# Two-layer graph network: fp16 halves of h1 turned in four pieces, s row copied earlier, adjacency quarters spread out

### Which function is being tuned?

```python
h = relu(layernorm(x))                       # x: 4096 x 256 fp32, adj: 4096 x 4096 int32
mask = adj > 0
agg = mask @ h / maximum(mask.sum(1), 1)
x = x + relu(concat([h @ W_self + b_self, agg @ W_nb + b_nb]) @ W_comb + b_comb)
h1 = relu(layernorm(x))
Wh = (h1 @ W).reshape(4096, 4, 64)           # 4 heads
sl, sr = einsum('nhd,hd->nh', Wh, a_l), einsum('nhd,hd->nh', Wh, a_r)
e = where(adj + eye > 0, leaky_relu(sl[:, :, None] + sr.T[None], 0.2), -inf)   # n, head, m
x = x + elu(einsum('nhm,mhd->nhd', softmax(e, axis=2), Wh).reshape(4096, 256))
```

### What was edited?

Four things change. ScalarE writes h1 twice, in fp32 and rounded to fp16 (`h1s`, in a part of `junk` that is free then); VectorE subtracts the two for the low half before the turn. TensorE turns the four fp16 pieces (two halves, two columns of blocks) by matmuls against an fp16 identity, after 12 rows of the next sum where it was 11, and ScalarE copies all 512 columns out of PSUM in one instruction. VectorE makes the low half ahead of its second block of mask bits, where it made it behind that. Between the layers, ScalarE's copy of the s row moves ahead of the first values and signs, and VectorE does `products(0)` and `lows(0)` ahead of `signs(0, 2)`. In the prologue SyncE loads one block of the adjacency matrix in three pairs (two quarters, one, one) where it was one in two pairs.

```diff
@@ -59,7 +59,7 @@
 UP = P // UN
 STORES = 32 * UN
 GD = 2 * D + 2
-TURN = 11
+TURN = 12
 XR = 4
 NCH = NK // CH
 NQ = NK // 2
@@ -105,6 +105,7 @@
         diag = sb("diag", [P, 2 * P], U16)
         ident = sb("ident", [P, P], F32)
         ones = sb("ones", [P, 1], F32)
+        ident16 = sb("ident16", [P, P], F16)
         g = sb("g", [P, NT, GD], F16)
         eps = sb("eps", [P, 1], F32)
 
@@ -192,6 +193,7 @@
         ps_r = ps_x[1]
         ps_s0 = ps_x[0][0:NJ // 2, 0:2 * P]
         s0_row = junk[0:NJ // 2, 0:2 * P * 4].bitcast(F32)
+        h1s = junk[:, 2 * P * 4:2 * P * 4 + 4 * D].bitcast(F16).rearrange("p (h d) -> p h d", h=2)
         ps_mm = ps_x + ps_a
         ps_hT = [ps_h, ps_w]
 
@@ -239,7 +241,7 @@
         norm1_ready = sem("norm1_ready")
         h1_ready = sem("h1_ready")
         h1T_ready = sem("h1T_ready")
-        h1T_high = sem("h1T_high")
+        h1_split = sem("h1_split")
         h1T_copied = sem("h1T_copied")
         wh_mm_ready = sem("wh_mm_ready")
         wh_ready = sem("wh_ready")
@@ -376,8 +378,8 @@
             for k in range(XR, NK):
                 sp.wait_ge(h_ready, k - XR + 1)
                 x_rows(sp, k, (0, 2), x_in)
-                adj_rows(sp, k // 2 - 1, (1, 3) if k % 2 else (0, 2))
-            for n in range(NK // 2 - 1, 2 * NT):
+                adj_rows(sp, (k - 1) // 3, ((0, 2), (1,), (3,))[(k - 1) % 3])
+            for n in range(NK // 3, 2 * NT):
                 adj_rows(sp, n, (0, 2, 1, 3))
 
             sp.wait_ge(s0_out, 16)
@@ -468,6 +470,7 @@
                                         channel_multiplier=1).then_inc(consts, 1)
             pool.wait_ge(consts, 4)
             nc.gpsimd.tensor_copy(diag[:, :].rearrange("p (n e) -> p e n", e=2), diagf).then_inc(consts, 1)
+            nc.gpsimd.tensor_copy(ident16[:, :], ident[:, :]).then_inc(consts, 1)
 
 
             def store_own(k):
@@ -592,11 +595,16 @@
                     last.then_inc(agg_ready, 1)
 
             def turn_h1(t, e):
-                pe.wait_ge(h1_ready, t + 1)
-                if not isinstance(t, int) or t >= 1:
+                pe.wait_ge(h1_split, t + 1)
+                if t >= 1:
                     pe.wait_ge(h1T_copied, t)
-                for c in range(2):
-                    last = nc.tensor.transpose(ps_h[:, c * P:(c + 1) * P], h1[:, e, c * P:(c + 1) * P], ident[:, :])
+                else:
+                    pe.wait_ge(consts, 6)
+                for hp in range(2):
+                    for c in range(2):
+                        last = nc.tensor.matmul(ps_h[:, (2 * hp + c) * P:(2 * hp + c + 1) * P],
+                                                h1s[:, hp, c * P:(c + 1) * P], ident16[:, :], start=True, stop=True,
+                                                skip_group_check=True)
                 last.then_inc(h1T_ready, 1)
 
             def wh_product(t, e):
@@ -735,16 +743,18 @@
                 act.wait_ge(var1_ready, t + 1)
                 nc.scalar.activation(std1[:, :], mv1[:, 1:2], ACT.Sqrt, bias=eps[:, 0:1]).then_inc(std1_ready, 1)
                 act.wait_ge(norm1_ready, t + 1)
-                if t >= 2:
-                    act.wait_ge(h1T_ready, t - 1)
-                nc.scalar.activation(h1[:, e, :], x1[:, e, :], ACT.Relu, bias=shift1[:, 0:1], scale=rstd1[:, 0:1]
+                if t:
+                    act.wait_ge(h1T_ready, t)
+                nc.scalar.activation(h1[:, e, :], x1[:, e, :], ACT.Relu, bias=shift1[:, 0:1], scale=rstd1[:, 0:1])
+                nc.scalar.activation(h1s[:, 0, :], x1[:, e, :], ACT.Relu, bias=shift1[:, 0:1], scale=rstd1[:, 0:1]
                                      ).then_inc(h1_ready, 1)
 
                 nc.scalar.activation(x1[:, e, :], x1[:, e, :], ACT.Copy, bias=-1.0).then_inc(x1m_ready, 1)
 
-            def high_h1T(t, e):
+            def copy_h1T(t, e):
                 act.wait_ge(h1T_ready, t + 1)
-                nc.scalar.activation(h1T[:, e, 0, :], ps_h[:, 0:D], ACT.Copy).then_inc(h1T_high, 1)
+                nc.scalar.activation(h1T[:, e, :, :].rearrange("p h d -> p (h d)"), ps_h[:, :], ACT.Copy
+                                     ).then_inc(h1T_copied, 1)
 
             def copy_wh(t, e, k):
                 act.wait_ge(wh_mm_ready, t + 1)
@@ -757,7 +767,7 @@
             for t in range(NT - 2):
                 norm1(t, t % 2)
                 store_x1(act, t)
-                high_h1T(t, t % 2)
+                copy_h1T(t, t % 2)
                 copy_wh(t, t % 2, t // 2)
                 store_wh(act, t)
                 if t == NJ + 1:
@@ -811,11 +821,11 @@
                                      ACT.Exp).then_inc(exp_ready, 1)
 
             norm1(NT - 2, 0)
-            high_h1T(NT - 2, 0)
+            copy_h1T(NT - 2, 0)
             signs(0, 0)
             copy_wh(NT - 2, 0, NK - 1)
             norm1(NT - 1, 1)
-            high_h1T(NT - 1, 1)
+            copy_h1T(NT - 1, 1)
             nc.scalar.activation(den[:, 0, 0:1], eps[:, :], ACT.Exp)
             copy_wh(NT - 1, 1, NK - 1)
             signs(0, 1, 1)
@@ -824,11 +834,11 @@
             act.wait_ge(dr_ready, 1)
             nc.scalar.activation(fac[:, 0, :, :], dr, ACT.Exp)
             nc.scalar.activation(fac[:, 1, :, :], dr, ACT.Exp, scale=SLOPE).then_inc(fac_ready, 1)
-            value_highs(0)
-            signs(0, 1, 1, True)
             act.wait_ge(sT_ready, 1)
             nc.scalar.activation(s_row.rearrange("q (n e) -> q e n", e=2), ps_s.rearrange("q (e n) -> q e n", e=2), ACT.Copy
                                  ).then_inc(s_row_ready, 1)
+            value_highs(0)
+            signs(0, 1, 1, True)
             value_highs(1)
             signs(0, 2)
             act.wait_ge(expo_ready, 1)
@@ -1031,11 +1041,11 @@
                 nc.vector.scalar_tensor_tensor(shift1[:, :], mv1[:, 0:1], -1.0, rstd1[:, :], ALU.mult, ALU.mult
                                                ).then_inc(norm1_ready, 1)
 
-            def low_h1T(t, e):
-
-                dve.wait_ge(h1T_high, t + 1)
-                nc.vector.tensor_tensor(h1T[:, e, 1, :], ps_h[:, 0:D], h1T[:, e, 0, :], ALU.subtract
-                                        ).then_inc(h1T_copied, 1)
+            def low_h1(t, e):
+
+                dve.wait_ge(h1_ready, t + 1)
+                nc.vector.tensor_tensor(h1s[:, 1, :], h1[:, e, :], h1s[:, 0, :], ALU.subtract
+                                        ).then_inc(h1_split, 1)
 
             def set_self_edges(k):
 
@@ -1063,10 +1073,8 @@
                 post(t, lambda: to_bits(n) if more else None)
                 if more:
                     turn(n)
-                if n + 2 < 2 * NT:
-                    to_bits(n + 1)
-                low_h1T(t, t % 2)
-                if n + 2 == 2 * NT:
+                low_h1(t, t % 2)
+                if more:
                     to_bits(n + 1)
                 if more:
                     turn(n + 1)
@@ -1185,12 +1193,12 @@
 
             dve.sem_inc(plus_ready, NJ)
             post(NT - 2, lambda: set_self_edges(NK - 2))
-            low_h1T(NT - 2, 0)
+            low_h1(NT - 2, 0)
             signs(0, 0)
             signs(0, 1)
             post(NT - 1, lambda: None)
             z_of(0, 0)
-            low_h1T(NT - 1, 1)
+            low_h1(NT - 1, 1)
 
 
             dve.wait_ge(sr_ready, NT - 1)
@@ -1212,13 +1220,13 @@
             dve.wait_ge(rall_ready, 1)
             nc.vector.tensor_tensor(dr, sr[:, :, H:2 * H].rearrange("p t h -> p h t"), r_all, ALU.subtract
                                     ).then_inc(dr_ready, 1)
-            signs(0, 2)
+            products(0)
             dve.wait_ge(s_compact, 1)
             nc.vector.tensor_tensor(y_c, s_c, r_all, ALU.add).then_inc(expo_step, 1)
             dve.wait_ge(expo_step, 1)
             nc.vector.scalar_tensor_tensor(bound, y_c, SLOPE, y_c, ALU.mult, ALU.max).then_inc(expo_step, 1)
-            products(0)
             lows(0)
+            signs(0, 2)
             products(1)
             z_of(0, 1)
             lows(1)
```

### Where does the old version spend its time?

One profiled execution on the slowest core, in us unless ns is written; L12 is line 12 of the kernel. 1 busy time (PEld: TensorE's weight loads), 2 busy tenths in 40 slices (PEclk: granted clock), 3 DMA queues, 4 the chain that ended last, 5 costly groups with the idle time before them and its releaser, 6 DMA issues.

```text
span 838.1 us, 26127 instructions
## 1 busy us (share of the span) xinstructions
PE 790.6 (94%) x10791; PEld 726.7 (87%) x10791; DVE 695.7 (83%) x1339; ACT 563.4 (67%) x841; POOL 155.4 (19%) x215
## 2 busy tenths in 40 slices
PE   6887999999999999499999999999999999999995
PEld 4333888888888888399999999999999999999995
DVE  4788777777877774788889999879998889998884
ACT  4664122222222223789999989999989999999991
POOL 2531445655545542000000000000000000000000
PEclk9999999999999999699999999999999999999998
DMA  9989999999999992400411101410110312022001
GB/s 226 293 251 291 276 291 304 314 339 349 326 288 302 279 290 94 106 6 26 81 31 40 50 8 43 100 50 0 50 50 17 84 50 44 6 50 51 13 13 38
DMA packets 95748, 115.68 MB, mean 138 GB/s; under 512 B 61580, under 2 KB 71504, under 8 KB 95696
## 3 DMA queue, kind: packets, MB, share of 16 engines
q1 hardware_dynamic: 78416, 92.50, 40.5%
q0 software_dynamic: 7712, 14.17, 5.5%
q10 hardware_dynamic: 9568, 8.39, 3.5%
HBM read 98.17 MB, written 16.85 MB: 137 GB/s over the span
## 4 chain that ended last, share of the span: by engine, by line
PE 67%; DVE 13%; ACT 10%; issue 4%; DMA 3%; POOL 1%; SPq 0%; DVEq 0%
PE ps_t L587 14%; PE ps_t L589 13%; PE ps_x L649 9%; PE ps_a L649 9%; PE ps_t L649 9%; ACT stage L778 8%; PE ps_w L649 4%; PE ps_h L649 4%; DVE stage L1098 3%; PE ps_w L608 3%; DMA own_scratch<-mask 3%; DVE stage L1088 2%; DVE stage L1109 1%; DVE g L1124 1%; ACT late L799 1%
## 5 line engine op out<-in xcount | busy, mean ns | idle before, releaser
L587 PE MATMUL ps_t<-g,mask 128*128 128x257 f16 x1024 | 229.3, 274 | 3.0 <-DVE mask L996 2.9
L589 PE MATMUL ps_t<-g,mask 128*128 128x256 f16 x1024 | 229.2, 273 | 0.0
L778 ACT ACTIVATE stage<-rows,sr 128x1024 int8<-128x1024 f32 x192 | 204.3, 1174 | 5.7 <-PE ps_w L649 5.7
L778 ACT ACTIVATE stage<-bits,sr 128x1024 int8<-128x1024 f32 x192 | 204.3, 1171 | 2.7 <-PE ps_w L649 2.7
L1098 DVE SCALAR_TENSOR_TENSOR stage<-stage,mask 128x1024 int32<-128x1024 int32 x128 | 156.1, 1219 | 22.6 <-ACT stage L778 22.2
L649 PE MATMUL ps_x<-g,stage 128*128 128x130 f16 x2048 | 158.7, 219 | 11.7 <-ACT late L830 5.2
L649 PE MATMUL ps_t<-g,stage 128*128 128x130 f16 x2048 | 158.5, 219 | 0.0
L649 PE MATMUL ps_a<-g,stage 128*128 128x130 f16 x2048 | 158.4, 219 | 0.0
L649 PEld LDWEIGHTS ps_x<-g,stage 128*128 128x128 fp8e4 x2048 | 127.4, 97 | 13.7 <-issue 13.6
L649 PEld LDWEIGHTS ps_t<-g,stage 128*128 128x128 fp8e4 x2048 | 127.3, 97 | 0.3
L649 PEld LDWEIGHTS ps_a<-g,stage 128*128 128x128 fp8e4 x2048 | 127.3, 97 | 0.1
(11 more groups left out here) (135 smaller groups left out, 800.6 us busy)
## 6 DMA issues: line engine op xcount, KB each, us to landing
mask<-in_adj SPq DMA_DIRECT2D x152, 256.0 KB, 16.8
stage<-in_adj SPq DMA_DIRECT2D x104, 256.0 KB, 8.1
own_scratch<-mask POOLq DMA_DIRECT2D x16, 256.0 KB, 6.9
rows<-own_scratch POOLq DMA_DIRECT2D x32, 128.0 KB, 6.7
rows<-in_x POOLq DMA_DIRECT2D x128, 32.0 KB, 6.5
bits<-s_scratch SPq DMA_DIRECT2D x8, 512.0 KB, 4.1
rows<-s_scratch SPq DMA_DIRECT2D x8, 512.0 KB, 4.6
late<-x_scratch SPq DMA_DIRECT2D x16, 256.0 KB, 3.2
```

The lines of the kernel that those rows point to most:

```text
L587: nc.tensor.matmul(ps_t32[e][:, 0:D + 1], at, g[:, 2 * kk + b, D:2 * D + 1], start=kk + b == 0, stop=kk == NK - 1 and b == 1, skip_group_c ...
L589: last = nc.tensor.matmul(ps_t32[e][:, 0:D], at, g[:, 2 * kk + b, 0:D], start=False, stop=kk == NK - 1 and b == 1, skip_group_check=True)
L778: nc.scalar.activation(sign_bytes(sgn, k, b), srow[gr % 2].rearrange("p (r n) -> p r n", n=2 * P), ACT.Sign, bias=sr[:, 2 * k + b, H + gr ...
```

### How long did it take before?

| | |
|---|---|
| time, median of 3 (lowest to highest) | 840.07 us (838.77 to 840.14) |
| profiled execution: its time, its span | 839.92 us, 838.1 us |
| busy: PE, DVE, ACT, POOL | 790.6, 695.7, 563.4, 155.4 us |
| 14 to 30 us: PE, DVE, ACT busy of 16.00 us; DMA share, GB/s | 14.92, 13.91, 9.80 us; 1.04, 274 |
| 40 to 50 us: PE, DVE, ACT busy of 10.00 us; DMA share, GB/s | 4.95, 7.09, 3.41 us; 0.86, 268 |
| 200 to 300 us (sums): PE, DVE, ACT busy of 100.00 us; DMA share, GB/s | 100.00, 76.90, 25.25 us; 1.03, 303 |
| 345 us to the end (second layer): PE, DVE, ACT busy of 495 us | 471.80 (8,196 matmuls), 439.66, 447.61 us |

### What was expected?

VectorE was taken to bound the kernel up to 82 us, TensorE from 82 to 336 us. The terms, -2.5 us in the prologue and near zero after it, gave 837.5 us, range 834 to 841.5 us.

### Faster or slower?

The edit hardly moved the run time (-0.43%).

The changed kernel takes 835.85 us against 840.12 us for the kernel before (medians of 20 runs each): a ratio of 0.9957, 95% interval 0.9938 to 0.9976, faster by 0.43%. Times are medians of all runs, while the ratios are taken over fast runs alone and so leave out slow ones: here two of the kernel after, of 865.18 and 867.70 us, and in the experiments single runs of 859.87, 854.14, 848.19 and, of the kernel before, 851.38 us. The profiled execution after took 835.42 us, with a span of 833.6 us.

What follows compares the result with a forecast made beforehand.

Steps and rivals of the forecast that it cites:

- Cause of the gain in the prologue: Prologue, up to 82 us: thinner adjacency loads save a third to a half of VectorE's 6.1 us store waits; 2 to 3 us with some slow products.
- The other term, that of the slow products: Prologue, behind the slow store: some time of slow products, such as six taking 2.74 us, goes; within the 2 to 3 us.
- the rival that the prediction named: Prologue: store latency is its own queue's, not the traffic's; with 0.1 us waits per tile, 843 us; slower had chance 0.14.
- The fp16 turn: Sums, 82 to 336 us: four fp16 products hold TensorE 0.23 us against 0.22; halves ready about 0.4 us early, period unchanged.
- The rival of a new wait of 0.1 us in each of 32 tiles: Sums: the halves' longer chain makes TensorE wait; with store latency from its own queue, 843 us; slower had chance 0.14.
- Loads that lead throughout, so that an earlier start is kept: Sums, 82 to 336 us: loads led their use throughout, so the earlier start is kept, with no loss.
- The longer chain behind the last sum: After the last sum: the second Relu joins the chain and adds 0.6 us.
- The early s row: Start of the second layer: TensorE starts 2.5 us earlier, but only 0.5 us stays, cancelling the second Relu's 0.6 us.

### Why was the prediction right on the time, and where its steps were off?

The main cause is the thinner adjacency loading of the prologue: with it one store, for which VectorE and behind it TensorE stood still, landed in 3.94 us where it took 7.80 us. With that edit alone the kernel took 835.96 us against 840.36 us, ratio 0.9940; with everything but that edit it took 841.93 us, ratio 1.0028. The whole change has 0.9957. The rest of the change, which is most of its code, brought no time.

Cause of the gain in the prologue: right, and mis-sized. The prediction said that VectorE stands still for one slow store of own rows among the adjacency loads, and that thinner loads would save 2 to 3 us: a third to a half of 6.1 us of waits for such stores, and some of the time of slow products behind them. Between the first such store and the first sum the profiles show 62.93 us before and 57.54 us after: 5.4 us. VectorE's waits for stores in that stretch fell from 6.1 to 2.5 us, by 59%, a little more than forecast. Nearly all of it is one wait, 4.44 us before and 1.10 us after, as the store landed sooner. The other term, that of the slow products, was given next to nothing, as a third to a half of 6.1 us is already 2.0 to 3.1 us. Before, TensorE stood still for 4.85 us behind the stalled VectorE, and six products then took 2.74 us at a granted clock of 0.50, the 1.2 GHz level; in the kernel after they took 1.47 us at 1.00 (2.4 GHz). That 1.3 us came back whole, as the stores at both ends of that stretch are 8.44 us apart before and 7.18 us after.

That the loads about that one store slow it is shown by moving only four quarters away from it: it landed in 4.85 us, the wait was 1.65 us, and the kernel took 836.84 us, ratio 0.9945. So the rival that the prediction named, a latency that is that of the store's own queue and not of the traffic, does not hold for this store. One place carries most of the gain: there GpSimd issues the store late, behind ten loads of rows, and VectorE needs the buffer soon. A later store took 8.61 us in the kernel after (8.21 us before) and cost a wait of only 1.36 us, as its buffer is not needed so soon. Moving those loads of rows was not tried.

The Trainium skill, "DMA: Bandwidth & Descriptors", section "Issuing engines are not separate DMA queues", says that transfers started from different engines end up on the same 16 DMA engines and interleave. The trace agrees: the slow store came from GpSimd and the loads that slowed it from SyncE, at a DMA share of 1.05 between 30 and 40 us.

The fp16 turn: right. The prediction held that four fp16 products hold TensorE as long as two fp32 turns, 0.23 against 0.22 us, and that the halves are ready about 0.4 us before the turn. The four pieces took 0.22 us, and the period of a tile is 7.93 us against 7.92 us. The halves were ready at 294.72 us for a turn at 295.16 us, 0.44 us ahead, and about as much in most tiles. The rival of a new wait of 0.1 us in each of 32 tiles did not come.

Loads that lead throughout, so that an earlier start is kept: wrong. With less loaded in the prologue the sums start 4.7 to 6.0 us earlier, and the adjacency blocks are sometimes late. In the profile of the changed kernel VectorE waits four times for them, 2.9 us, and one tile's turn comes 1.47 us late. With the s row's copy put back to its old place, one execution had 12.7 us of such waits and took 842.06 us, 4.4 us over that kernel's median; with the four quarters moved, one had 19.0 us and took 840.9 us, 4.1 us over. The profiles of the kernel before, of the kernel with the old loads put back and of the one with the thinner loads alone list none.

The two profiles side by side hide what was given back. From the first sum's start to the end of the last it took 336.40 - 82.38 = 254.02 us before and 330.75 - 76.36 = 254.39 us after, with the old loads put back 333.59 - 80.89 = 252.70 us, and with the thinner loads alone 333.14 - 77.69 = 255.45 us. The first and the last of these began at half clock, which cost an estimated 1.3 and 2.9 us (worked out in the last section). Without that, three of the four come to 252.6 to 252.7 us. The kernel after is the fourth: its profile lost 1.7 us in the sums, where its late blocks lie, and the profile with the thinner loads alone kept its early start.

In the two executions with most of the waits the DMA engines were as busy as in the others (share 1.04 to 1.05 from 100 to 200 us) but moved 280 and 287 GB/s there, against 311 to 330 GB/s in the other four profiles. Why the same traffic runs at another rate in some executions is open. So is how much of the lateness comes from the earlier start and how much from the one or two blocks fewer that the prologue has loaded by then; no run parts them.

The longer chain behind the last sum: right. The prediction priced the second Relu in it at 0.6 us. From the last counts to the turn of the largest r it took 8.09 to 8.30 us in three profiles with halves and 7.42 to 7.67 us in three with fp32 turns: 0.4 to 0.9 us.

The early s row: right. The prediction said that of a start of the second layer some 2.5 us earlier only 0.5 us would stay. Against the kernel with the copy put back to its old place, TensorE's first products came 2.2 us earlier, and at the next wait for VectorE 0.64 us were left. In time it made no difference that the runs could tell: ratio 0.9960 without the early copy against 0.9957.

Why the kernel with the halves and the early s row but the old loads is slower than before, by 0.28% in the ratio and 1.6 us in the medians, is not explained. The chain costs 0.4 to 0.9 us and the s row gives 0.6 us back, so the two nearly cancel. That the 0.44 us of slack before the turn leaves TensorE more exposed to late loads is a guess: it was not tried alone, and this kernel's profiled execution was one of its faster ones.

That the time came out near the forecast of 837.5 us is in part luck: the prologue gave 5.4 us where 2.5 us was forecast, and some of it was given back by late blocks, which the forecast put at nothing. The two errors partly cancel.

### What carries over to other kernels?

Where an engine waits for a store to free a small ring, look at what loads lie about that store: prefetch that is not needed soon can be thinned there, as far as its lead allows, and moving four of its pieces was worth 0.55% here. A gain at the start of a stage that lives on a full DMA is only kept as far as its loads lead; check that lead at the end of the stage and in more than one execution. An engine that starts earlier gains nothing beyond the next wait for a producer whose pace has not changed.

### What did the runs show of the hardware that was not expected?

TensorE waited 2.93 us for VectorE before the first sum in every profile, but did not start it at the same clock. These are stretches of the kernel before (start and end in us; length in us; busy us and instructions of PE, PEld, DVE, ACT, POOL; granted clock; DMA share; GB/s): the products behind the 4.85 us of idle time, the first sum's start, and 3 us later.

```profile
44.88:47.62 2.74, 2.74 (x7) 1.17 (x8) 2.57 (x10) 1.25 (x3) 1.32 (x3) 0.50 0.63 217
...
82.38:85.20 2.82, 2.82 (x14) 1.99 (x15) 2.29 (x8) 0.00 (x0) 0.54 (x1) 0.50 1.05 254
85.50:90.00 4.50, 4.50 (x44) 4.00 (x42) 3.66 (x4) 0.00 (x0) 1.24 (x1) 1.00 1.03 259
```

The same of the kernel after:

```profile
76.36:80.00 3.64, 3.64 (x34) 3.24 (x35) 2.72 (x9) 0.00 (x0) 0.72 (x2) 1.00 1.04 274
```

And of the kernels with the thinner loads alone, with four quarters moved, with the old loads put back, and with the s row put back:

```profile
77.69:84.00 6.31, 6.31 (x32) 4.48 (x33) 4.88 (x11) 0.00 (x0) 1.84 (x2) 0.53 1.04 268
```

```profile
77.45:80.00 2.55, 2.55 (x13) 1.84 (x14) 1.44 (x5) 0.00 (x0) 0.54 (x1) 0.54 1.05 296
```

```profile
80.89:84.00 3.11, 3.11 (x29) 2.76 (x30) 2.14 (x7) 0.00 (x0) 0.54 (x1) 1.00 1.04 256
```

```profile
77.53:81.00 3.47, 3.47 (x32) 3.09 (x33) 2.85 (x9) 0.00 (x0) 0.85 (x2) 1.00 1.03 249
```

After the same idle time the sums began at half clock for some 2.8 us in one profile, for about 6 us in another, and at full clock in a third. With 14 matmuls in 2.82 us against 34 in 3.64 us, that is an estimate of 1.3 us lost before (2.82 - 14 x 3.64 / 34) and, in the same way, 2.9 us with the thinner loads alone. The three kernels with fp32 turns began at or near half clock, the three with halves at full clock. With one profile of each, that can be chance or belong to the kernels; no run here decides it. The Trainium skill, "TensorE: Matmul & The Clock Gate", section "What's actually happening", gives the array's clock two levels, 1.2 and 2.4 GHz; the granted clocks of 0.50 and 1.00 agree.

Two fp32 turns of a 128 x 128 block in the kernel before and four fp16 ones in the kernel after hold TensorE equally long:

```profile
206.82 0.38 PE L599 MATMUL ps_h<-ident,late 128*128 128x128 f32 x2
207.04 0.27 PE L587 MATMUL ps_t<-g,mask 128*128 128x257 f16 x1
```

```profile
200.00 0.39 PE L605 MATMUL ps_h<-ident,junk 128*128 128x128 f16 x4
200.22 0.27 PE L590 MATMUL ps_t<-g,mask 128*128 128x257 f16 x1
```

From the turns to the next product it is 0.22 us in both: a fp32 turn held TensorE for 0.11 us, twice as long as a fp16 one, so that splitting into halves buys the engine nothing there.
